# One block for the attention and expert stages, and expert products in three passes of rounded halves

### What does this kernel compute?

```python
x = _L0_conv_ref(x, Wt, Wp, Wg, Ww, gamma, beta)        # (8, 16, 32, 256), batch norm over all tokens
t = x.reshape(8, 512, 256)
t = t + _L1_attn_ref(_ln_t(t), Wq, Wk, Wv, Wo)          # 16 heads of 16, causal, per sequence of 512
t = t + _L1_ffn_ref(_ln_t(t), router_w, w1, w2)

def _L1_ffn_ref(x, router_w, w1, w2):                   # E = 8 experts of width 256, TOP_K = 2
    xf = x.reshape(4096, 256)
    probs = jax.nn.sigmoid(xf @ router_w.T)
    top_w, sel = jax.lax.top_k(probs, 2)
    top_w = top_w / (top_w.sum(-1, keepdims=True) + 1e-20)
    h = jnp.einsum('td,edw->etw', xf, W1e)
    a = jnp.square(jax.nn.relu(h))
    y = jnp.einsum('etw,ewd->etd', a, W2e)
    cw = jnp.zeros((4096, 8)).at[arange[:, None], sel].set(top_w)
    return jnp.einsum('etd,te->td', y, cw)
```

### What does the change do?

Attention and experts become one block; the expert stage no longer has buffers or banks of its own, and its five engine programs are called at the ends of those of attention. w1 and w2 are split once, in the last attention step, into a rounded half (`hi`, ScalarE copies to float32r) and what is left of it (`lo`, VectorE subtracts). The activations are split the same way in each tile, and each product is made in three float32r passes (hi hi, hi lo, lo hi) in place of one float32 product. The copy `sqT` goes from VectorE to ScalarE, and the second product of a tile comes one step later. The ring of results has 6 buffers (4 before).

The residuals of the last sequence but one are scattered behind the run of steps. The last sequence's scatters go in the order first choices, residuals, second choices, and each has semaphores of its own. The loads of tiles wait for first choices alone, the first four take their residuals later (`EARLY`), and the spare rows of second choices are written between loads. The first three tiles of second choices are weighed ahead of their sum and added later (`LATE`).

```diff
+RING, YRING = 8, 6
 # attention, before the steps
+        split_at = list(range(20, 20 + 2 * 8, 2))
+        def weight_part(j):
+            if j < 4:
+                c, at = divmod(j, 2)
+                return [keep[n][:, c, at * 1024:(at + 1) * 1024] for n in ("w1_hi", "w1_lo", "w1")]
+            return [keep[n][:, 2 * (j - 4):2 * (j - 3)].rearrange("p e c d -> p (e c d)") for n in ("w2_hi", "w2_lo", "w2")]
 # SyncE, after the steps
-            pad(sp, 0)
+            pad(sp, 0, range(0, E // 2))
+            load_tiles(sp, lambda e: pad(sp, 1, (e,)))
 # GpSimd
-                    if g == 1 and b >= 2:
+                    if g == 1 and 2 <= b < B:
                         scatter_sum(b - 2, range(ST))
             run(pool, step)
-            scatter(B - 1, range(ST))
+            scatter_sum(B - 2, range(ST))
+            scatter(B - 1, range(ST), (0,))
+            scatter_sum(B - 1, range(ST))
+            scatter(B - 1, range(ST), (1,))
+            scatter_tiles(pool)
 # ScalarE, in the step, behind exp(b, k)
+                    if b == B - 1 and k in split_at:
+                        j = split_at.index(k)
+                        if j == 0:
+                            act.wait_ge(w_in, 32)
+                            act.wait_ge(scattered_sum, 16 * ST * (B - 2))
+                            for half in range(2):
+                                act.wait_ge(stack_in[half], 16 * STACK * B)
+                            act.wait_ge(v_done, 2 * B)
+                        hi, _, raw = weight_part(j)
+                        act.activation(hi, raw, ACT.Copy).then_inc(keep["wh_sb"], 1)
 # ScalarE, after the steps
-            pad(act, 1)
+            pad(act, 0, range(E // 2, E))
+            finish_tiles(act)
 # VectorE, in the step, behind the maxima of unit k
+                    if b == B - 1 and k - 1 in split_at:
+                        j = split_at.index(k - 1)
+                        dve.wait_ge(keep["wh_sb"], j + 1)
+                        hi, lo, raw = weight_part(j)
+                        dve.tensor_tensor(lo, raw, hi.bitcast(F32), ALU.subtract).then_inc(keep["wl_sb"], 1)
 # VectorE, after the steps
             then(dve.tensor_copy(keep["row"], rowf))
+            dve.sem_inc(keep["row_set"], 1)
+            weigh_tiles(dve)
```

More of the change, by code:

```diff
@@ L349, in attention_program @@
         yT = sb("yT", [P, DC, S])
+        with ExitStack() as tiles:
+            keep["w2_hi"] = tiles.enter_context(nc.sbuf_tensor("w2_hi", [P, E, WC, D], F32R))
+        xhT, x_lo = sb("xhT", [P, DC, S], F32R), sb("x_lo", [P, DC, S], F32R)
+        w_hi, w_lo = keep["qkv_hi"], keep["qkv_lo"]
+        qh, ql = (sb(n, [P, DC, S], F32R) for n in ("qh", "ql"))
+        with ExitStack() as tiles:
+            for n in ("xgT_lo", "sqT_lo"):
+                keep[n] = [tiles.enter_context(nc.sbuf_tensor(f"{n}{i}", [P, DC, P], F32R)) for i in range(2)]
+        kh, kl = (sb(n, [P, DC, S], F32R) for n in ("kh", "kl"))
         lst, lmv, lrs = sb("lst", [P, ST, 6]), sb("lmv", [P, ST, 2]), sb("lrs", [P, ST])
@@ L352, in attention_program @@
         xh = xhm[:, :, META:META + D]
[L354 to L360, removed]
+        qst = [keep["qst0"], keep["qst1"]]
         kst = [keep["kst0"], keep["kst1"]]
@@ L509, in attention_program, with pad @@
         block = ctx.enter_context(nc.Block())
-        def pad(eng, k):
-            for e in range(E):
+        split_at = list(range(20, 20 + 2 * 8, 2))
[4 more added lines that the diff above has]
+            return [keep[n][:, 2 * (j - 4):2 * (j - 3)].rearrange("p e c d -> p (e c d)") for n in ("w2_hi", "w2_lo", "w2")]
+        load_tiles, scatter_tiles, finish_tiles, weigh_tiles, run_tiles = experts_program(nc, io, keep, [*sc, *mx, pv, *pm], sem)
+        def pad(eng, k, which):
+            for e in which:
                 at = eng.value_load(keep["free_row"][0:1, k, e:e + 1], min_val=(k * E + e) * CAP, max_val=(k * E + e) * CAP + NTOK)
-                eng.dma_start(keep["rows"][bass.ds(at, P)], spare_rows[:, E if k else e, :]).then_inc(keep["pads_in"], 16)
+                eng.dma_start(keep["rows"][bass.ds(at, P)], spare_rows[:, E if k else e, :]).then_inc(keep["pads_in"][k], 16)
         @block.sync
@@ L589, in causal, with scatter @@
                                        pattern=[[0, GH], [1, P]], channel_multiplier=-1).then_inc(causal_sb, 1)
-            def scatter(f, tiles):
+            def scatter(f, tiles, choices=range(TOPK)):
                 pool.wait_ge(slot_sb, 2 * (f + 1))
@@ L596, in scatter @@
                 for i in tiles:
-                    for k in range(TOPK):
+                    for k in choices:
                         pool.indirect_dma_start(keep["halves"], bass.IndirectOffsetOnAxis(ap=sloti[f % 2][:, k, i:i + 1], axis=0),
-                                                xhm[:, i, k * META:k * META + DW], None).then_inc(scattered, 16)
+                                                xhm[:, i, k * META:k * META + DW], None).then_inc(scattered[k], 16)
             def scatter_sum(f, tiles):
@@ L835, in place_rows @@
                 then(dve.tensor_reduce(slotf[:], place[:], AX.X, ALU.add))
-                after(dve, scattered, 16 * TOPK * ST * (f - 1))
+                for k in range(TOPK):
+                    after(dve, scattered[k], 16 * ST * (f - 1))
                 after(dve, scattered_sum, 16 * ST * (f - 1))
@@ L889, in step @@
                         after(dve, xfT_done, DC * f)
-                        after(dve, scattered, 16 * TOPK * ST * f)
+                        for c in range(TOPK):
+                            after(dve, scattered[c], 16 * ST * f)
                         dve.wait_ge(ln_rs, 2 * m + 2)
@@ L1281, in _, with expert_tiles @@
                       ).then_inc(rank_done, 1)
-def experts_program(nc, io, keep):
-    res, ident = keep["res"], keep["ident"]
+            run_tiles(pe)
+def expert_tiles(nc):
     with ExitStack() as ctx:
@@ L1289, in sb @@
             return ctx.enter_context(nc.sbuf_tensor(name, shape, dt))
[L1291 to L1395, removed]
-                    dve.tensor_tensor(sq[j % 2][:], hid[j % 2][:], hid[j % 2][:], ALU.mult).then_inc(sq_sb, 1)
-                j = s - 2
-                if j >= 0:
-                    k, r = j // KT, j % RING
-                    dve.wait_ge(y_done, j + 1)
-                    if k == 0:
-                        dve.wait_ge(x_in[r], 16 * (j // RING + 1))
-                    else:
-                        dve.wait_ge(r_in[r], 16 * (j // RING + 1 - uses(RING, r, KT)))
-                    if j >= YRING:
-                        i = j - YRING
-                        dve.wait_ge(y_out[i % RING], 16 * (i // RING + 1))
-                    share = xg[r][:, 1:2] if k == 0 else xg[r][:, D + 1:D + 2]
-                    dve.scalar_tensor_tensor(y[j % YRING][:, META:DW], YP[j % 2][:, 0:D], share, xg[r][:, DW + META:2 * DW], ALU.mult, ALU.add
-                                             ).then_inc(y_sb, 1)
@@ L1412, in _ @@
-        @block.tensor
-        def _(pe):
-            pe.wait_ge(keep["w_in"], 32)
-            def expert(s):
-                k, j = divmod(s, KT)
-                return pe.value_load(keep["expert"][0:1, k, j:j + 1], min_val=0, max_val=E - 1)
-            held = {0: expert(0)}
-            for s in range(TILES + 2):
-                if s < TILES:
-                    at = 0 if s // KT else META
-                    pe.wait_ge(x_in[s % RING], 16 * (s // RING + 1))
-                    after(pe, xT_sb, s - 1)
-                    for c in range(DC):
-                        mm = pe.transpose(XP[s % 2][:, c * P:(c + 1) * P], xg[s % RING][:, at + c * P:at + (c + 1) * P], ident[:])
-                    mm.then_inc(xT_done, 1)
-                j = s - 2
-                if 0 <= j < TILES:
-                    pe.wait_ge(sq_sb, j + 1)
-                    after(pe, sqT_sb, j - 1)
-                    for c in range(WC):
-                        mm = pe.transpose(AP[j % 2][:, c * P:(c + 1) * P], sq[j % 2][:, c * P:(c + 1) * P], ident[:])
-                    mm.then_inc(sqT_done, 1)
-                j = s - 1
-                if 0 <= j < TILES:
-                    pe.wait_ge(xT_sb, j + 1)
-                    after(pe, relu_sb, j - 1)
-                    for c in range(DC):
-                        mm = pe.matmul(HP[j % 2][:, 0:W], xgT[j % 2][:, c, :], w1[:, c, bass.ds(held.get(j) * W, W)],
-                                       start=(c == 0), stop=(c == DC - 1))
-                    mm.then_inc(h_done, 1)
-                if 0 < s < TILES:
-                    held[s] = expert(s)
-                j = s - 2
-                if 0 <= j < TILES:
-                    pe.wait_ge(sqT_sb, j + 1)
-                    after(pe, y_sb, j - 1)
-                    for c in range(WC):
-                        mm = pe.matmul(YP[j % 2][:, 0:D], sqT[j % 2][:, c, :],
-                                       w2[:, bass.ds(held.get(j), 1), c, :].rearrange("p e d -> p (e d)"),
```

(17 more changed lines are left out.)

144 lines of the change are left out of this document (added).

### What did one profiled run look like?

One profiled execution on the slowest core, in us unless ns is written; L12 is line 12 of the kernel. 1 busy time (PEld: TensorE's weight loads), 2 busy tenths in 40 slices (PEclk: granted clock), 3 DMA queues, 4 the chain that ended last, 5 costly groups with the idle time before them and its releaser, 6 DMA issues. The chain is left out here.

```text
span 931.3 us, 14974 instructions
## 1 busy us (share of the span) xinstructions
PE 776.4 (83%) x4641; PEld 523.0 (56%) x4641; DVE 549.2 (59%) x1528; ACT 350.3 (38%) x681; POOL 310.1 (33%) x371
## 2 busy tenths in 40 slices
PE   6999556899999898988988989988720799989994
PEld 5888443556555554655545646444410577767873
DVE  1444436666587788877877877652442355535552
ACT  2222120154555454554555546445400233323331
POOL 4424000021121442434415425344424144424442
PEclk9999875777999999999999999878955799989998
DMA  7310047452704516438146163015117466635551
GB/s 249 93 55 27 0 54 82 72 68 35 98 8 68 117 38 84 88 59 127 46 70 115 44 89 82 19 46 205 46 37 231 143 172 171 170 111 155 163 167 52
DMA packets 53580, 87.54 MB, mean 94 GB/s; under 512 B 9888, under 2 KB 24480, under 8 KB 53249
## 3 DMA queue, kind: packets, MB, share of 16 engines
q1 hardware_dynamic: 44000, 62.45, 32.9%
q0 software_dynamic: 8352, 22.04, 7.5%
q10 hardware_dynamic: 1152, 2.11, 0.8%
HBM read 30.93 MB, written 30.87 MB: 66 GB/s over the span
## 5 line engine op out<-in xcount | busy, mean ns | idle before, releaser
L650 ACT ACTIVATE prob<-sc 128x512 f32<-128x512 f32 x320 | 183.6, 599 | 193.9 <-PE sc L1119 189.9
L767 DVE CUSTOM_DVE_ANT_0 mx<-mx,causal_row 128x512 f32<-128x512 f32 (+1 forms) x256 | 155.7, 636 | 50.8 <-PE mx L1095 50.4
L1095 PE MATMUL mx<-kst,qst 48*128 48x256 f32 (+3 forms) x512 | 163.7, 398 | 15.1 <-DMA kst<-kh 7.1
L588 POOL TENSOR_SCALAR_AFFINE_SELECT prob<-prob 128x512 f32<-128x512 f32 x128 | 79.8, 637 | 282.3 <-ACT prob L650 281.3
L1119 PE MATMUL sc<-qst,kst 50*128 50x128 f32 (+3 forms) x512 | 144.3, 374 | 19.4 <-ACT prob L650 19.1
L1119 PEld LDWEIGHTS sc<-qst,kst 50*128 50x128 f32 x512 | 75.2, 194 | 83.7 <-issue 40.3
L770 DVE TENSOR_REDUCE rmax<-mx 128x2 f32<-128x512 f32 x96 | 65.7, 690 | 67.7 <-PE mx L1099 63.5
L1095 PEld LDWEIGHTS mx<-kst,qst 48*128 48x128 f32 x512 | 86.0, 198 | 32.5 <-DVE rmax L767 17.9
L1452 PE MATMUL yp<-w,sqT 128*128 x312 | 88.5, 407 | 5.8 <-DVE sqT L1391 5.4
L1396 DVE TENSOR_TENSOR sq<-hid 128x256 f32<-128x256 f32 x78 | 33.1, 425 | 93.9 <-ACT hid L1382 93.9
L1131 PE MATMUL pv<-prob,val 128*32 128x512 f32 (+3 forms) x1024 | 86.3, 483 | 0.0
(11 more groups left out here) (186 smaller groups left out, 1304.0 us busy)
## 6 DMA issues: line engine op xcount, KB each, us to landing
xg<-rows_dram SPq DMA_DIRECT2D x39, 258.0 KB, 3.0
xg<-rows_dram SPq DMA_DIRECT2D x78, 129.0 KB, 2.2
qst<-qh SPq DMA_DIRECT2D x64, 128.0 KB, 4.3
kst<-kh SPq DMA_DIRECT2D x64, 128.0 KB, 4.7
xs<-xT_dram SPq DMA_DIRECT2D x8, 512.0 KB, 3.7
qst<-ql SPq DMA_DIRECT2D x32, 128.0 KB, 4.7
kst<-kl SPq DMA_DIRECT2D x32, 128.0 KB, 4.9
w<-w_dram SPq DMA_DIRECT2D x2, 2048.0 KB, 11.3
```

Of the source, the lines that this page charges most:

```text
L588: pool.affine_select(out=blk, in_=blk, compare_op=ALU.is_ge, fill=0.0, base=0, pattern=[[0, GH], [1, P]], channel_multiplier=-1).then_inc( ...
L650: act.activation(dst, src, ACT.Exp, scale=HD ** -0.5).then_inc(exp_sb, 1)
L767: dve.tensor_tensor_reduce(mx[at % 3][:, 0:w], mx[at % 3][:, 0:w], causal_row[:, S - w:S], 1.0, NEG, ALU.add, ALU.max, rmax[:, i, half, co ...
L1095: mm = pe.matmul(bank[:, k * w:(k + 1) * w], stacked(qst[p], v + k, KROWS, i * P, (i + 1) * P), stacked(kst[p], v + k, KROWS, 0, w), start ...
```

### How long did it take before?

| | before |
|---|---|
| time, median of 3 runs | 932.54 us (931.87 to 934.2) |
| time of the profiled execution | 933.02 us |
| span of its profile | 931.3 us |
| PE busy in the span | 776.4 us (83%) |
| DVE busy | 549.2 us (59%) |
| ACT busy | 350.3 us (38%) |
| POOL busy | 310.1 us (33%) |
| DMA traffic | 87.54 MB |

### What happened to the run time?

The edit cost 1.2% of the run time.

| | before | after |
|---|---|---|
| time, median of 4 runs | 933.25 us | 943.82 us (942.88 to 945.79) |
| ratio to the kernel before | | 1.0122, 95% interval 1.0082 to 1.0161 |
| span of the profile | 931.3 us | 944.0 us |

901 us was predicted, with 889 to 915 us as the range. The time went the other way and lies outside it.

The account below looks back on a forecast made before the run. The prediction took TensorE and VectorE, both near 1.9 us a tile, to bound the expert stage at 2.05 us a tile. It summed 932.5 - 19 - 19 - 2.5 - 4 + 13 to about 901 us, range 889 to 915 us.

Parts of the forecast that it names:

- the weight split: Last attention step: eight ScalarE copies and eight VectorE subtractions, about 1.1 us each, plus some 5 us wait; 13 us charged.
- the shorter passes: Expert stage: float32r passes start 0.12 us apart, twelve need 1.44 us against 1.85 us for today's products; about 19 us saved.
- the turn to second choices: Expert stage, between first and second choices: stalls 4.8 us today; late sums should hide 4 us.
- the seam: Between attention and experts: fewer scatters ahead of the first tile, so it comes some 19 us sooner.
- a tile of 2.05 us: Expert stage: PE and VectorE both near 1.9 us a tile, handing tiles back and forth; 78 x 0.24 us saved.
- The rival: Expert tiles, constant-expert run: exchange of PE, ScalarE and VectorE sets the pace, tile stays 2.25 to 2.35 us; no chance given.
- the earlier norm: Last norm: residual scatters that held it up, with VectorE waiting 4.1 us, move behind it; 2.5 us saved.
- bad case: Expert stage: exchange takes 2.7 us a tile, stage loses 32 us, splits cost 20, about 959 us; slower given 0.03.

### Why was the prediction wrong?

**Main cause: the three-pass products with their splits cost some 17 us, where they were to save 6.** The forecast charged the weight split 13 us and credited the shorter passes with 19. With float32 products from unsplit weights and all the rest of the change kept, the kernel took 927.4 us, 0.993 of the kernel before; with the three passes it took 943.8 us, 1.012 of it. Of that the last attention step is 15 us (32.4 against 47.5 us), and in return a tile got no shorter: 2.38 us on average, against 2.31 us with float32 products. Even with the addresses made constant, which frees the passes from the delay below, a tile takes 2.20 us and the kernel 928.1 us: the passes then earn back the splits and no more.

In the two profiles the stretch of the tiles, forecast 23 us shorter (19 by the tiles and 4 by the turn to second choices), is 11.2 us longer. That is some 34 of the 43 us between forecast and measurement. The rest is about 3.4 us less at the seam, 2 us more in the last attention step, and 4.5 us ahead of it that no run explains.

**The step that failed: a tile of 2.05 us, 0.24 us under the 2.29 us of the kernel before.** It was summed from twelve passes at 0.12 us, four transposes, and VectorE's four operations, and took for granted that TensorE is fed as fast as it computes. The passes do start 0.12 us apart. But the weights' addresses come from a register that is loaded per tile, and TensorE's own sequencer does this in line with its matmuls. The timeline of PE in one tile of the kernel after (start, duration, idle before):

```profile
765.99 0.28 PE L1521 MATMUL mx<-w_hi,xgT 128*128 x1
766.11 0.28 PE L1521 MATMUL mx<-w_lo,xgT 128*128 x1
766.22 0.29 PE L1521 MATMUL mx<-w_hi,xgT_lo 128*128 x1
766.79 0.38 PE L1532 MATMUL pm<-w_hi,sqT 128*128 x1 [0.28 <-DVE sqT_lo L1459]
```

The trace's records of the sequencer in the same tile (start in us, duration in ns, operation; weight loads in between are left out) show what it did meanwhile:

```
765.592    32 ALU_OP           address, first product
765.715   527 TENSOR_LOAD      expert of the next tile
766.300   151 FUSED_REGOPS     its check
766.509    18 SEQ_ASSERT
766.586    51 EVENT_SEMAPHORE
766.691    46 FUSED_REGOPS     address, second product
766.786   186 LDWEIGHTS        second product, first pass
```

From the load's start to the next weight load is 1.07 us, and the first product's six passes were used up 0.45 us before its end. This load is a long one, 527 ns; from 750 to 820 us the time from a load's start to the second product's first weight load is 0.85 us in the median of 29 tiles. Releasers are inferred, and the one in the timeline's last row above (VectorE's `sqT_lo`) is not it: the program has TensorE wait there for the `sqT_lo` of the tile before, made about a tile earlier.

The experiments bear out the sequencer as the cause. With the expert of each tile a constant, so that neither loads nor address operations are left, the gap of 0.46 us between the two products fell to 0.12 us, a tile to 2.20 us and the kernel to 928.1 us. With the 77 register loads put back and their values unused it fell alike (928.3 us), so the loads alone don't delay TensorE. There the load starts 0.05 us before the first product's first weight load, in the changed kernel 0.32 us behind it (medians), and so has fewer passes left to hide behind. The address operations alone are less well covered. With one register loaded once for all tiles the kernel took 927.0 us, but its trace has no address operations past the first tile either. Only the last pair of products has address operations and no load; its gap is 0.12 us in each of the four profiles that have three passes and register addresses. That only both together delay TensorE is so shown for the gap, by four pairs, and not by the time of a whole kernel. The first address operation of a product also carries its wait for a semaphore, which with constants stands at the weight load; no run separates the two.

Before, the float32 records start 0.216 us apart, with the same register load but four address operations a tile in place of eight. The gap from one product to the next was 0.24 us in the median, hardly more than their own pace, and 0.32 us on average. The rival, that the exchange of two buffers between TensorE, ScalarE and VectorE sets the pace, is ruled out as the cause of the 0.46 us; some of it shows in the 2.20 us that are left, with the loads of rows.

The Trainium skill (FP8 and Floating Point Precision, TensorE Precision Notes) says that true FP32 takes four passes through the array. The trace is near that: two records 0.216 us apart make a float32 product of 256 columns, 0.43 us against 0.12 us for one rounded pass, 3.6 to one. The Trainium skill (DMA: Bandwidth & Descriptors, Latency and other measured facts) also has a floor of about 600 ns for `tensor_load`. On TensorE's sequencer 29 loads from 750 to 820 us took 334 ns on average and 297 ns at the least; the measurement decides. From a load's end to the next product's weight load, over its check, a semaphore step and an address operation, another 0.55 us passed.

**The splits, charged 13 us: about right.** VectorE's last moments came 15.2 us later, counted from the norm of the seventh sequence. Without the splits that step is 15 us shorter. Copies of 1.08 us and subtractions of 1.22 us are what was estimated; the wait in front of them was taken for 5 us and is 8.5 us. The forecast named the residual scatters alone. But the weights' own 4 MB land only 14.9 us after their issue, 0.6 us before the copy begins. Cutting the wait on the scatters to four sequences left 6.7 us of it, and the kernel at 941.8 us.

**The seam, credited with 21.5 us with the earlier norm: 18.1 us.** The mechanism was right. What is left of the seam ends with the eight spare-row transfers, 2.1 MB in all: the tile loads' wait for them ends at 724.95 us, 5.7 us after SyncE had issued its last of them, and the first tile is turned at 728.25 us.

**The turn to second choices, credited with 4 us by sums that are added late: it cost some 4.3 us.** Long tiles were 8.1 and 3.9 us before, 7.4 us above the pace of the others, and 8.0, 7.4 and 3.4 us after, 11.7 us above it. The first stall stays, because rows four tiles on are loaded only behind the landing of every first-choice scatter. The late sums add a second: three results are scattered later, and the ring of eight row buffers waits for them. With no late sums the kernel took 936.8 us, ratio 1.005 against 1.012, 7 us less.

**The forecast's bad case, 2.7 us a tile because the exchange of buffers leaves TensorE idle and its granted clock falls, didn't come about.** TensorE does stand idle, but for its sequencer, and a tile takes 2.38 us. In steady tiles the granted clock is 0.98 after and 1.00 before; it plays no part there.

### What carries over to other kernels?

With matmuls that start 0.12 us apart in place of 0.22 us, TensorE's own sequencer came to hold back the tiles of this kernel, whose operands are addressed by registers: 16 us of the whole. So count register loads, address operations and semaphore steps per tile against the time of the passes that are queued ahead of them. A median gap only 0.02 us above the pace of the records, as here before the change, says that the limit is near. And look in the trace whether an edit removed only what it was to remove: one register in place of 78 also took the address operations away.

Weights that arrive late can't be split early: a split in a stage whose pace hangs on the same engine should be placed by the landing of its data. Four units later the splits gave some 5.6 us here, with intervals that overlap. A deferred result also defers the buffers that hang on it: without the late sums the kernel was 7 us faster.

### What did the runs show of the hardware?

- On TensorE's sequencer a register load with its check took 0.59 us in the median, and 0.85 us passed from its start to the next product's first weight load; address operations started some 0.12 us apart. The loads alone (77 of them) were hidden behind passes of 0.12 us, the address operations alone in the four places where no load follows. Both together left TensorE idle 0.34 us between the products of a tile.
- Two weight transfers of 2 MB each, issued 0.5 us apart, landed after 8.2 and 14.9 us. Four indirect scatters of residuals issued while they were under way took 4.3 to 6.1 us to land, against 2.7 us in the median for four indirect scatters of normed rows issued 7 to 11 us before the weights.
- While ScalarE waited 8.5 us and PE with it, the granted clock stood at 0.51, and over the 44 us behind it at 0.71, against 0.90 in the like stretch of the kernel before.
